# Two attention stages of an eight-core kernel: 128-row stacks, table on GpSimd, two queues for sends, idle products

### What does this kernel compute?

```python
x = x + _L0_attn_a_ref(_layernorm(x), ...)     # touched
x = x + _L0_ffn_ref(...)
x = x + _L0_attn_b_ref(...)
x = x + _L0_ffn_ref(...)
x = x + _L1_attn_a_ref(_layernorm(x), ...)     # touched
x = x + _L1_ffn_ref(...)
x = x + _L1_attn_b_ref(...)
x = x + _L1_ffn_ref(...)

def _L0_attn_a_ref(x, ...):                    # 16 heads of 8, 1024 positions
    gl = (x.mean(axis=1) @ gate_w + gate_b) + einsum('bhr,rhm->bhm', mod, mod_basis)
    wts = topk_sparse(gl, 8)
    kern = einsum('bhm,hmp->bhp', wts, sum_w(amps * sin(freqs * pos + phases)))
    causal_kern = ALPHA * step(kern) * window  # the table, one row a head
    scores = causal_kern[i - j] + qm[i] + km[j] + MIX * qc @ kc.T / sqrt(8)
    attn = softmax(where(causal, scores, -1e9))
    ...

def _L1_attn_a_ref(x, ...):                    # latent attention, 16 heads of 8 + 4 rotary
    Q, K = concat([Qc, rope(Qr)]), concat([Kc, rope(Kr)])
    scores = where(causal, clip(Q @ K.T, -80, 80), -inf) / sqrt(12)
    ...
```

### What does the change do?

First pass: the products read all 128 rows of the stacks, so the load of ones into rows 96 to 98 and the clearing of all rows are waited for before its first tile; these ones are loaded ahead of the second group's sends. Table: GpSimd does all columns, VectorE none. Gate: the four small transfers of its trip through DRAM are issued by ScalarE. At the end of the start stage the last product of the table comes before tile 7, and the step on VectorE before the lows of tiles 8 and 9. Latent attention: stacks of 128 rows, the upper 64 cleared by GpSimd; the last group's keys are sent from ScalarE's queue; quad 1 is loaded when quad 0 has landed; 6 and 5 products that nothing reads run at the end of the projection and at the start of the attention.

```diff
@@ first_pass_tile
-            nc.tensor.matmul(bank[:, c:to], qs[0:FIRST_ROWS, slot, j, u * P:(u + 1) * P], ks[0:FIRST_ROWS, slot, j, k:k + to - c],
+            nc.tensor.matmul(bank[:, c:to], qs[:, slot, j, u * P:(u + 1) * P], ks[:, slot, j, k:k + to - c],
@@ attention_two_pass
-        def finish_table(wait, eng, cols, step):
-            eng.tensor_tensor(sf[:, cols], te[:, cols], sf[:, cols], ALU.subtract).then_inc(step, 1)
-            ...
-            eng.tensor_tensor(tb[:, cols], sf[:, cols], steps[1][:, cols], ALU.mult).then_inc(b_ready, 1)
         def _(pool):
-            finish_table(pool, nc.gpsimd, slice(GROUP, SEQ), b_step)
+            nc.gpsimd.tensor_tensor(sf, te[:, 0:SEQ], sf, ALU.subtract).then_inc(b_step, 1)
+            pool.wait_ge(b_step, 1)
+            nc.gpsimd.tensor_tensor(sf, te[:, 0:SEQ], sf, ALU.subtract).then_inc(b_step, 1)
+            pool.wait_ge(b_step, 2)
+            nc.gpsimd.tensor_tensor(tb[:, 0:SEQ], sf, steps[1][:], ALU.mult).then_inc(b_ready, 1)
...
-            finish_table(dve, nc.vector, slice(0, GROUP), b_step_v)
@@ l0a_start, sync
             fill_stacks(sp, D, qs, ks, constants_in, False)
-            sp.wait_ge(g_out, 1)
-            sp.dma_start(mods[0], g4[:, 0:256]).then_inc(g_back, 16)
-            sp.dma_start(mods[1], g4[:, 256:384]).then_inc(g_back, 16)
+            sp.wait_ge(cleared, 3)
+            fill_stacks(sp, D, qs, ks, C["stack_ones_in"], True)
             send(1)
-            sp.wait_ge(g_back, 32)
-            sp.dma_start(gl[:, 0:M], mods[0]...).then_inc(g_in, 16)
-            sp.dma_start(gl[:, M:M + R], mods[1]...).then_inc(g_in, 16)
...
@@ l0a_start, vector
-            for t in range(WITH_PHASES, TILES_AHEAD):
+            for t in range(WITH_PHASES, WITH_PHASES + 2):
                 tile_lows(t)
             dve.wait_ge(n_done, H)
             dve.wait_ge(sg_ready, 1)
             nc.vector.tensor_scalar(te[:, 0:SEQ], pN[:], 0.0, None, ALU.is_gt)
+            for t in range(WITH_PHASES + 2, TILES_AHEAD):
+                tile_lows(t)
@@ l0a_start, scalar
             nc.scalar.activation(g4[:], pG[0:BATCH, 0:384], ACT.Copy).then_inc(g_out, 1)
+            act.wait_ge(g_out, 1)
+            act.dma_start(mods[0], g4[:, 0:256]).then_inc(g_back, 16)
+            act.dma_start(mods[1], g4[:, 256:384]).then_inc(g_back, 16)
             shift_phases(4)
             sines(1)
             sines(3)
+            act.wait_ge(g_back, 32)
+            act.dma_start(gl[:, 0:M], mods[0]...).then_inc(g_in, 16)
+            act.dma_start(gl[:, M:M + R], mods[1]...).then_inc(g_in, 16)
@@ l0a_start, tensor
                 if t == 0:
                     pe.wait_ge(constants_in, 16 * FIRST_CONSTANTS)
+                    pe.wait_ge(C["stack_ones_in"], 16)
+                    pe.wait_ge(cleared, 4)
                     pe.wait_ge(stack_in[0], 16 * STACK_LOADS)
...
             tile(WITH_PHASES)
-            tile(WITH_PHASES + 1)
             kernels(H // COLS - 1)
-            for t in range(WITH_PHASES + 2, TILES_AHEAD):
+            for t in range(WITH_PHASES + 1, TILES_AHEAD):
                 tile(t)
@@ l1_attn_a
-            rows, quad = 72, 4
-            qs, ks = (... [rows, 2, quad, SEQ], BF16) ...)
+            qs, ks = (... [P, 2, 4, SEQ], BF16) ...)
@@ l1a_project
+        def send_keys(eng, g): ...            # waits for low["k"], then the three transfers of kc
+        def send_key_angles(eng, g): ...      # the same of kr
         def _(sp):
-                    sp.wait_ge(low["k"], g + 1)
-                    send_parts(sp, dram["kc"], ...)
+                    if g < GROUPS - 1:
+                        send_keys(sp, g)
...
         def _(pool):
+            pool.wait_ge(xn_ready, GROUPS - 1)
+            for stack in stacks:
+                nc.gpsimd.memset(stack[P // 2:].rearrange("p s j t -> p (s j t)").bitcast(F32), 0.0)
         def _(act):
+            send_keys(act, GROUPS - 1)
+            send_key_angles(act, GROUPS - 1)
         def _(pe):
+            keep_running(nc, pT, xt[:, GROUPS - 1, :], 6)
+
+def keep_running(nc, bank, rows, n):
+    for _ in range(n):
+        nc.tensor.matmul(bank[:], rows[:, 0:P], rows, start=True, stop=True)
@@ attention_columns
-            load_quad(sp, qs, ks, dram, 0, loaded[0])
-            load_quad(sp, qs, ks, dram, 1, loaded[1])
+            for quad in (0, 1):
+                load_quad(sp, qs, ks, dram, quad, loaded[quad])
+                sp.wait_ge(loaded[quad], 16 * QUAD_LOADS)
             load_near(sp, D, B)
...
+            keep_running(nc, pO[0], v_all[:, 0:GROUP_BLOCKS, :].rearrange("p k d -> p (k d)"), 5)
             for m in range(AHEAD):
                 scores(m)
```

More of the change, by code:

```diff
@@ L1172, in send_parts @@
         sp.dma_start(dram[b, :, pos:pos + n, cols], src).then_inc(sent, 16)
-STACKS, STACK_ROWS, FIRST_ROWS = 4, 96, 54
+STACKS, STACK_ROWS = 4, 96
 STACK_LOADS = 4
@@ L1298, in attention_two_pass @@
             ("s2_done", "e_done", "multiplied", "multiplied_v", "added", "f_done", "pv_done", "o_out"))
-        b_step_v = sem("b_step_v")
         b_step, b_ready, t_ready, stored = sem("b_step"), sem("b_ready"), sem("t_ready"), sem("stored")
@@ L1341, in store @@
                         sp.dma_start(O["den"][lo:lo + QUAD, :], sums).then_inc(sent[par], 16)
-            sp.wait_ge(b_ready, 2)
+            sp.wait_ge(b_ready, 1)
             for kind, src in ((1, tb), (0, te)):
@@ L1365, in _ @@
                 sp.wait_ge(sent[par], (QUADS // 2 - par) * STORES * 16)
-        def finish_table(wait, eng, cols, step):
-            eng.tensor_tensor(sf[:, cols], te[:, cols], sf[:, cols], ALU.subtract).then_inc(step, 1)
-            wait.wait_ge(step, 1)
-            eng.tensor_tensor(sf[:, cols], te[:, cols], sf[:, cols], ALU.subtract).then_inc(step, 1)
-            wait.wait_ge(step, 2)
-            eng.tensor_tensor(tb[:, cols], sf[:, cols], steps[1][:, cols], ALU.mult).then_inc(b_ready, 1)
         def table_of(eng, n, src):
@@ L1436, in second_pass @@
                 slot, j = quad % SLOTS, s % QUAD
-                if n == 0:
-                    pe.wait_ge(C["stack_ones_in"], 16)
                 if s == 0:
@@ L1525, in out @@
                 nc.scalar.activation(co[:, quad % 2, :], pO[:], ACT.Copy).then_inc(o_out, 1)
-            act.wait_ge(b_ready, 2)
+            act.wait_ge(b_ready, 1)
             nc.scalar.activation(te[:, 0:SEQ], tb[:, 0:SEQ], ACT.Exp, scale=-1.0).then_inc(t_ready, 1)
@@ L1804, in _ @@
             fill_stacks(sp, D, qs, ks, constants_in, False)
-            sp.wait_ge(g_out, 1)
-            sp.dma_start(mods[0], g4[:, 0:256]).then_inc(g_back, 16)
-            sp.dma_start(mods[1], g4[:, 256:384]).then_inc(g_back, 16)
+            sp.wait_ge(cleared, 3)
+            fill_stacks(sp, D, qs, ks, C["stack_ones_in"], True)
             send(1)
-            sp.wait_ge(g_back, 32)
-            sp.dma_start(gl[:, 0:M], mods[0].rearrange("b (h m) -> (b h) m", m=M)).then_inc(g_in, 16)
-            sp.dma_start(gl[:, M:M + R], mods[1].rearrange("b (h r) -> (b h) r", r=R)).then_inc(g_in, 16)
             sp.wait_ge(sent, 16 * SENDS * GROUPS)
@@ L1814, in _ @@
                 load_stack(sp, qs, ks, qd, kd, qm, km, quad, stack_in[quad])
-                if quad == 0:
-                    sp.wait_ge(cleared, 4)
-                    fill_stacks(sp, D, qs, ks, C["stack_ones_in"], True)
         @block.gpsimd
@@ L2010, in _ @@
             sines(3)
+            act.wait_ge(g_back, 32)
+            act.dma_start(gl[:, 0:M], mods[0].rearrange("b (h m) -> (b h) m", m=M)).then_inc(g_in, 16)
+            act.dma_start(gl[:, M:M + R], mods[1].rearrange("b (h r) -> (b h) r", r=R)).then_inc(g_in, 16)
             for h in range(4, H):
@@ L2886, in l1_attn_a @@
                     for n, rows in (("qc", P), ("kc", P), ("qr", 64), ("kr", 4))}
-            rows, quad = 72, 4
-            qs, ks = (inner.enter_context(nc.sbuf_tensor(f"{tag}_{n}", [rows, 2, quad, SEQ], BF16)) for n in ("qs", "ks"))
+            qs, ks = (inner.enter_context(nc.sbuf_tensor(f"{tag}_{n}", [P, 2, 4, SEQ], BF16)) for n in ("qs", "ks"))
             ceiling = inner.enter_context(nc.sbuf_tensor(f"{tag}_ceiling", [P, 2, 3 * GROUP], F32))
@@ L2897, in weights, with l1a_project @@
                 sp.dma_start(wo[:], D["L1_attn_a_W_O"]).then_inc(out_in, 16)
-            l1a_project(nc, D, x, C, f"{tag}p", v_all, dram, weights)
+            l1a_project(nc, D, x, C, f"{tag}p", v_all, dram, weights, (qs, ks))
             attention_columns(nc, D, B, f"{tag}a", dram, v_all, cx, den, co, qs, ks, ceiling, loaded, ceiling_in)
         l1a_output(nc, x, C, f"{tag}o", cx, den, co, take, wo, sel, C["l1a_out_in"])
-def l1a_project(nc, D, x, C, tag, v_all, dram, weights):
+def l1a_project(nc, D, x, C, tag, v_all, dram, weights, stacks):
     L = 100
@@ L2945, in l1a_project, with send_keys, send_key_angles @@
         SENDS = 4 * len(RUNS)
+        def send_keys(eng, g):
+            eng.wait_ge(low["k"], g + 1)
```

(11 more changed lines are left out.)

### Where does the old version spend its time?

The page is one execution under the profiler, slowest core; times in us unless marked ns, Lnnn a source line. Parts: engine busy times, 40 slices in busy tenths (PEclk is TensorE's granted clock), DMA queues, the critical chain, the costliest instruction groups (busy, mean ns, idle before and its releaser), DMA issues. The chain is left out here.

```text
span 916.5 us, 11448 instructions; the slowest of 8 cores (905.8 to 916.5 us)
## 1 busy us (share of the span) xinstructions
PE 735.8 (80%) x3909; PEld 389.3 (42%) x3909; DVE 593.9 (65%) x1253; ACT 494.4 (54%) x746; POOL 358.8 (39%) x270
## 2 busy tenths in 40 slices
PE   3767799998764799988796089985897899999757
PEld 1321223333232475446473023223675466666445
DVE  4666988989766544225455269987864966565364
ACT  3874136668522544475552158982893345455446
POOL 3900358899611004400000109803314345655450
PEclk9765569999987799999798659998999999999969
DMA  5490580450001620000226883302000000000000
GB/s 132 142 149 15 112 200 21 94 112 8 2 0 30 172 93 1 1 0 1 93 94 216 219 257 59 59 7 78 1 1 2 0 1 2 1 2 2 0 1 12
DMA packets 34532, 54.80 MB, mean 60 GB/s; under 512 B 6745, under 2 KB 23771, under 8 KB 33582
## 3 DMA queue, kind: packets, MB, share of 16 engines
q1 hardware_dynamic: 34473, 54.07, 23.2%
HBM read 45.20 MB, written 7.80 MB: 58 GB/s over the span
## 5 line engine op out<-in xcount | busy, mean ns | idle before, releaser
L1405 POOL TENSOR_TENSOR l0aa_e<-l0aa_e,l0aa_et 128x1024 f32<-128x1024 f32 (+1 forms) x53 | 112.6, 2152 | 31.7 <-ACT l0aa_e L1540 31.4
L2562 POOL TENSOR_TENSOR l1b_total<-l1b_total,l1b_e 128x448 f32<-128x448 f32 (+6 forms) x105 | 73.8, 734 | 55.5 <-ACT l1b_e L2708 55.1
L3227 ACT ACTIVATE l1aa_e<-l1aa_e 128x1536 f32<-128x1536 f32 x48 | 71.1, 1483 | 24.3 <-DVE l1aa_e L3257 15.3
L1219 DVE TENSOR_REDUCE l0a_low<-l0aa_pP 128x8 f32<-128x1024 f32 x62 | 75.2, 1223 | 12.9 <-PE l0aa_pP L1213 12.1
L128 POOL TENSOR_TENSOR ahead_ln_rstd<-ahead_ln_var_eps,minus_half 128x4 f32<-128x4 f32 x6 | 7.6, 1272 | 181.5 <-DVE ahead_ln_var_eps L77 181.5
L1540 ACT ACTIVATE l0aa_e<-l0aa_pS 128x512 f32<-128x512 f32 x108 | 60.9, 594 | 31.8 <-PE l0aa_pS L1448 19.9
L3190 PE MATMUL l1aa_pS<-l1a_qs,l1a_ks 72*128 72x512 bf16 (+3 forms) x192 | 45.7, 369 | 30.6 <-DMA l1a_ks<-l1a_kr 24.0
L3259 DVE SCALAR_TENSOR_TENSOR l1aa_e<-l1aa_pS,l1a_ceiling 128x1536 f32<-128x1536 f32 x32 | 53.9, 1749 | 4.5 <-PE l1aa_pS L3190 4.5
L2708 ACT ACTIVATE l1b_e<-l1b_bank 128x512 f32<-128x512 f32 x56 | 33.1, 593 | 40.8 <-DVE l1b_bank L2620 40.5
L1206 PE MATMUL l0aa_pP<-l0a_ks,l0a_qs 54*128 54x512 bf16 (+3 forms) x166 | 46.8, 392 | 10.2 <-DVE l0a_low L1219 4.4
L1448 PE MATMUL l0aa_pS<-l0a_qs,l0a_ks 128*128 128x512 bf16 (+2 forms) x192 | 48.7, 341 | 4.1 <-ACT l0aa_e L1540 3.0
(11 more groups left out here) (525 smaller groups left out, 1848.2 us busy)
## 6 DMA issues: line engine op xcount, KB each, us to landing
f_wB<-l0f_weights SPq DMA_DIRECT2D x16, 512.0 KB, 7.0
l0aa_et<-l0a_table SPq DMA_DIRECT2D x4, 1536.0 KB, 8.8
l1b_near_q<-n_L_attn_b_near_by_query SPq DMA_DIRECT2D x1, 3072.0 KB, 22.1
l0aa_et<-l0a_table SPq DMA_DIRECT2D x4, 512.0 KB, 10.9
l_w<-in_L_ffn_w SPq DMA_DIRECT2D x2, 1024.0 KB, 8.9
l0a_qs<-l0a_qd SPq DMA_DIRECT2D x4, 384.0 KB
l0a_ks<-l0a_kd SPq DMA_DIRECT2D x4, 384.0 KB
l1a_ceiling<-in_causal_ceiling SPq DMA_DIRECT2D x1, 1536.0 KB, 12.9
```

What stands on the lines that cost most here:

```text
L1219: return nc.vector.tensor_reduce(low, bank.rearrange("p (u t) -> p u t", t=P), AX.X, ALU.min)
L1405: nc.gpsimd.tensor_tensor(es, es, t, ALU.mult).then_inc(multiplied, heads)
L2562: nc.gpsimd.tensor_tensor(rows, rows, e[:, s - 2, at:at + LOCAL - kb * HALF], ALU.add).then_inc(added, 1)
L3227: nc.scalar.activation(es, es, ACT.Exp, scale=1 / ROOT).then_inc(e_done, 1)
```

### How long did it take before?

| | |
|---|---|
| time, 3 runs | 918.15 us median (915.43 to 919.07) |
| the profiled execution | 918.26 us; span of its slowest core 916.5 us (the cores: 905.8 to 916.5) |
| busy share of the span | PE 80%, DVE 65%, ACT 54%, POOL 39% |
| mean granted TensorE clock of that core | 0.886 |
| start of the two-pass stage | 0 to 90.8 us |
| its attention block: first pass alone, second pass | from 90.9 us; from 120.1 us |
| tile reductions of the first pass (line 1219) | 1223 ns each, x62 |
| sends of the last group in latent attention | 508.7 to 516.0 us, all issued by SyncE |
| its products of scores | 529.3 to 613 us |

### What was expected?

The prediction took TensorE at half clock to set the pace where both attentions open. Net -6 us in the two-pass stage and -8.5 in the latent attention summed to -14.5, so 904 us, within 895 to 913.

### What happened to the run time?

Change in run time: -1.6%.

The changed kernel takes 904.17 us (median of 4 runs, lowest 903.91) against 918.35 us of the kernel before in the same comparison: a ratio of 0.9844, 95% interval 0.9806 to 0.9882, 14.2 us less.

What follows compares the result with a forecast made beforehand.

Steps and rivals of the forecast that it cites:

- The main cause: Openings of both attentions: few-row products leave TensorE at half clock, setting the pace; 128-row and idle products raise the clock beforehand.
- The clock's term: Two-pass stage: the higher clock takes about 3 us off the opening of the second pass.
- VectorE freed of the table: Two-pass stage: reductions start about 4 us sooner; GpSimd's table ends 1.4 us later, which the first pass hides.
- Four issues on ScalarE: Two-pass stage: four issues on ScalarE's queue lengthen its busy phase chain by about 1 us.
- Loading quad 0 alone: Latent attention, first load to first product: 11.1 us with shared transfer engines; quad 0 alone saves about 3.
- Sends on two queues: Latent attention: the last sends on two queues save 1.5 us, as the engines stay nearly full.
- The clock in the latent attention: Around 545 us: the clock gives back VectorE's idle time, 4 us; afterwards VectorE sets the pace as before.
- The other side: Rows don't affect clock; later table, ScalarE's issues and later near-table load cancel gains: about 920 us; 0.10 within 0.5%, 0.04 slower.
- -6 and -8.5 us: Net terms forecast: -6 us for the two-pass stage, -8.5 us for the latent attention.

### Why was the prediction right in its sum, and wrong in its shares?

The forecast was 904 us and the time 904.17. The main cause was named rightly. That the sum came out this close is luck: its terms missed by up to 6.6 us each, in ways that cancelled.

**The main cause: products of few rows held TensorE at 1.2 GHz.** The prediction said that TensorE sets the pace at half clock where both attentions open, and that 128-row products would raise the clock. That held. With the first pass of the changed kernel put back to 54 rows TensorE was busy 23.70 of 25.60 us and stayed at 1.2 GHz, and the kernel took 911.75 us; with 128 rows as the only change to the kernel before it took 899.49 us, a ratio of 0.9741. The rows that are added hold zeros on the query side, so it is the rows that are read which count, not what is in them. The Trainium skill's page "TensorE: Matmul & The Clock Gate", Part 1, says that the default state is throttled and that activity releases the throttle, by how busy the engine has recently been. Taken as busy time that would have had the clock up in both stretches; the rows of these runs show otherwise, and they decide.

**The clock's term was mis-sized.** The prediction gave it 3 us in the two-pass stage, at the opening of the second pass alone. Undoing the 54-row part costs 9.6 us of traced time: 4.4 before the attention block, 0.55 in its first part and 5.0 in the second pass, less 0.35 ahead of them. The step that failed was to look for the half clock only where TensorE had no idle time: the start of the stage, with its tiles between sines, had a mean clock of 0.62 and went from 42.0 to 36.6 us. The prediction also put the half clock of the second pass's opening down to 54-row products; there they ran among the second pass's own, which read 128 rows already, and both together had TensorE busy 10.00 of 10 us at 0.50.

**VectorE freed of the table: minus 4 us was forecast, about nothing came.** The reductions did start at once, and at half clock that is worth 3.5 us of the block's first part. At full clock the second pass began 1.95 us sooner and ended no sooner: with half of the table given back to VectorE the attention's two parts take 146.7 us against 146.5, and the kernel took 901.3 to 902.5 us. The prediction said that the first pass hides GpSimd's later table. It does not: the table's load then goes out 2.4 to 3.4 us ahead of the small transfer that the second pass needs, and not 8.7 us. That transfer lands after 7.7 to 10.5 us by core, where it took 2.1 to 4.2 us with half of the table given back. TensorE waits 1.6 to 4.3 us for it (3.43 on core 0), and the clock is at 0.50 for the next 4 us.

**Four issues on ScalarE: about 1 us was forecast, about 3 came.** With these transfers on SyncE again the attention block began at 84.65 us, not 87.7, and the kernel took 901.11 us. The cost of the issues was mis-sized: on two cores that wait for nothing they alone held the chain of sines up by 2.3 and 2.5 us. The wait for the write to land was put at nothing; it comes on top on the other six cores, and the loss is 2.9 us in the median and 4.8 on the worst.

**Loading quad 0 alone: minus 3 was forecast, minus 0.45 came** (10.65 to 10.2 us from the start of the latent attention's block to its first score product). The prediction took sharing with quad 1 as the reason for the 11.1 us that it read on one core. Core 0 before, and changed (stretch, busy PE, PEld, DVE, ACT, POOL, PEclk, DMA share, GB/s):

```profile
514.90:525.30 10.40, 0.02 (x1) 0.03 (x2) 0.00 (x0) 1.28 (x1) 4.01 (x8) 0.50 0.95 155
```

```profile
504.10:514.30 10.20, 6.56 (x11) 2.66 (x12) 0.00 (x0) 1.28 (x1) 4.02 (x8) 0.80 0.69 117
```

The transfer engines are less busy, 0.69 against 0.95, and the load takes nearly the same time; what was queued behind it did not hold it up. What sets it is open; it was not tried.

**Sends on two queues: minus 1.5 was forecast, minus 0.85 came** (11.9 to 11.05 us from the last group's last split into bf16 parts to the attention's block). That is less than the spread between cores (10.4 to 14.0 us after the change), and no run undid this part alone, so it is not shown.

**The clock in the latent attention: minus 4 was forecast, minus 2.95 came** (81.25 to 78.3 us from the first score product to the last), and it is the rows' doing. With 72 rows and the idle products kept the stretch took 85.25 us; with 128 rows and none of the idle products, 78.9.

**The other side**, that rows make no difference to the clock, is refuted; two of its minor parts, the later table and ScalarE's issues that cost what they should bring, are what happened.

So the terms forecast were -6 and -8.5 us, and the traces have -10.8 and -4.25. All but the rows is a net loss of 1.5 us of traced time against the rows alone (2.75 lost in the two-pass stage, 1.25 won in the latent one). The measured distance is larger, 904.17 against 899.49 us, but the two were not timed in the same comparison: the kernel before took 918.35 us in the one and 923.45 in the other, and the two ratios stand 1.0% apart. How much of it is the kernel is not settled. Timed beside the rows alone was the changed kernel with only the gate's transfers given back to SyncE; it took 901.11 us, and the traced stretches of the two sum to 292.55 and 292.95 us.

### What carries over to other kernels?

Where TensorE is busy without a break and the profile still grants it half its clock, look at how many rows its products read: going to 128 rows, all of the added ones zeros, cost a clearing on an idle engine and gave 2.6%. Give a term for the clock to every stretch whose mean clock is low, not only to those where TensorE has no idle time. Before moving a piece of work off a busy engine, ask what its later end does to the order of the transfers behind it. And do not issue small transfers from an engine inside a chain without pricing them: four cost the chain more than 2 us here before any waiting.

### What did the runs show of the hardware?

- Products over 72 rows did not keep TensorE's clock up: it fell from 1.00 to 0.50 under them, and stayed there at 5.00 of 5 us busy in two stretches. The same products over 128 rows, of which rows 72 to 127 are zeros, had it at 1.00 after one stretch of 5 us at 0.56, at only 2.47 of 5 us busy.
- A first pass over 54 rows, with short 128-row products for the mask between, ran at 0.50 on all eight cores while TensorE was busy 23.70 of 25.60 us. But few rows do not exclude the full clock: in the second pass of the kernel before, 54-row products ran among 128-row ones, first 10.00 of 10 us busy at 0.50 and from then on at 1.00, and in the 54-row run one core of eight had a mean of 0.84 in the start of the stage. What exactly the clock follows is open.
- At full clock neither form is slower than the other by more than 2%: 216 and 219 ns for the shortest products of the first pass.
- Four small transfers issued by ScalarE held its chain up by 2.3 to 2.5 us without any waiting. The second write among them was waited out 3.9 to 6.2 us after its issue on the six cores that waited, beside bulk sends on SyncE's queue.
- Three transfers of 8 KB each, issued 2.4 to 3.4 us behind the start of a table load of 2.3 MB, landed after 7.7 to 10.5 us in the median; issued 8.7 us behind it, after 2.1 to 4.2 us.
- From the block's begin to the first score one quad of stacks took 10.2 us to load alone and 10.65 with a second quad and more behind it.
